# Eight-core layer kernel: group statistics joined in two steps, raw sums of the extra channels, spare matmuls before the second layer, first and last blocks in halves

## The diff under test

- Statistics: the aggregation over the first 11 (second layer: 12) columns of statistics is done early, group by group, in the load and in late blocks of the first layer (`join_early`); its result is written back as one record of statistics, and `finish` aggregates that record and the remaining columns. The mean goes to the matmul without a copy.
- Variance: ScalarE reads the variance from PSUM, and the Newton step is three instructions with their working rows in PSUM.
- Extra channels: the width sums of the values are taken from the raw data (`raw_extra_sums`) in the gap, and the mean is taken off afterwards through the bias of ScalarE's Square; the centring for the squares is moved from VectorE to GpSimd.
- In the second gap TensorE runs 13 matmuls of 128x512 on the band constants into s_ps and one more behind the variance (`warm_up`); nothing reads their result.
- Halves: the first block of each layer is centred, squared and cut in halves, with the transposition of the deviations between the two halves of its matmuls; the last block is cut, divided, added and stored in halves.

```diff
+EARLY = [11, 12]
+WARM_UP = [13, 1]
...
-        mean_ps, var_ps, turn_ps = den_ps[:, 0:GROUPS], den_ps[:, BANK:BANK + GROUPS], num_ps[:, 0:P]
+        mean_ps, var_ps, turn_ps = den_ps[:, 0:GROUPS], den_ps[:, BANK:BANK + GROUPS], den_ps[:, P:2 * P]
+        var_work = den_ps[:, BANK + GROUPS:BANK + 3 * GROUPS].rearrange("p (n k) -> p n k", n=2)
...
+        FIRST, ENDS, LAST = [0, NBLOCK], [0, NBLOCK, 2 * NBLOCK - 1], [2 * NBLOCK - 1]
+        def counted(q, halved):
+            return q + 1 + sum(p <= q for p in halved)
+        def counted_half(q, halved, b):
+            return counted(q, halved) - (1 - b if q in halved else 0)
+        def pieces(q, halved):
+            return [slice(0, 1), slice(1, 2)] if q in halved else [slice(0, 2)]
...
+                    for part in pieces(q, FIRST):
+                        segs = slice(part.start * PSEG, part.stop * PSEG)
+                        count = segs.stop - segs.start
+                        nc.gpsimd.tensor_tensor(centred[q % 2][:, segs, 0:n], rows[:, segs, 0:n],
+                                                mean_row[:, 0:n].unsqueeze(1).to_broadcast([P, count, n]),
+                                                ALU.subtract).then_inc(rows_centred, 1)
+                def centre_extra():
+                    pool.wait_ge(extra_kept, TILES)
+                    nc.gpsimd.tensor_scalar(extra_sq, extra_in, mean_row[:, P:P + 1], None, ALU.subtract
+                                            ).then_inc(extra_centred, 1)
...
+                    for part in pieces(q, LAST):
+                        segs = slice(part.start * PSEG, part.stop * PSEG)
+                        pool.wait_ge(weighed, q + (part.stop if q in LAST else 1))
+                        nc.gpsimd.tensor_tensor(rows[:, segs, 0:n], rows[:, segs, 0:n], ratio[:, segs, :],
+                                                ALU.subtract).then_inc(rows_out, 1)
...
+                    act.wait_ge(sums_given, 3 * layer + 2)
+                    nc.scalar.activation(var_work[:, 0, :], var_ps, ACT.Ln, bias=bias_var[:],
                                          scale=VAR_SCALE).then_inc(log_given, 1)
                     act.wait_ge(log_given, 2 * layer + 1)
-                    nc.scalar.activation(var_work[:, 2, :], var_work[:, 1, :], ACT.Exp, bias=bias_rstd[:],
+                    nc.scalar.activation(rstd_guess[:], var_work[:, 0, :], ACT.Exp, bias=bias_rstd[:],
                                          scale=-0.5).then_inc(log_given, 1)
...
                 def take_extra():
+                    act.wait_ge(raw_summed, HALVES)
+                    act.wait_ge(scales_ready, 1)
+                    one, mix = extra_scale[:, 0:1], extra_scale[:, 1:2]
                     for j in range(HALVES):
-                        act.wait_ge(extra_summed, HALVES + j + 1)
-                        nc.scalar.activation(extra_sq[:, j, :], extra_ps[1][j], ACT.Square,
-                                             scale=rstd_row[:, P:P + 1]).then_inc(extra_taken, 1)
+                        near_s, far_s = (extra_ps[1][j].rearrange("p (h e) -> p h e", e=EXTRA)[:, :, e]
+                                         for e in range(EXTRA))
+                        less, mixed_less = extra_scale[:, 2 + j:3 + j], extra_scale[:, 4 + j:5 + j]
+                        nc.scalar.activation(extra_add[1][:, :, j, 1], near_s, ACT.Square, bias=less, scale=one
+                                             ).then_inc(extra_taken, 1)
+                        nc.scalar.activation(extra_add[1][:, :, j, 0], near_s, ACT.Square, bias=mixed_less, scale=mix
+                                             ).then_inc(extra_taken, 1)
+                        nc.scalar.activation(far_num[:, j, :], far_s, ACT.Square, bias=mixed_less, scale=mix
+                                             ).then_inc(extra_taken, 1)
+                def copy_extra():
+                    near_d = extra_both(0, 0)
+                    act.wait_ge(extra_summed, HALVES)
+                    nc.scalar.activation(extra_add[0][:].rearrange("p h j e -> p j h e")[:, :, :, 1], near_d, ACT.Copy
+                                         ).then_inc(extra_copied, 1)
+                    nc.scalar.activation(extra_add[0][:].rearrange("p h j e -> p j h e")[:, :, :, 0], near_d, ACT.Copy,
+                                         scale=mix_col).then_inc(extra_copied, 1)
...
+                def finish_last(q):
+                    for b in range(2):
+                        act.wait_ge(den_done, 2 * q + b + 1)
+                        if b == 0:
+                            act.wait_ge(rows_out, q - RECIPS + 1)
+                        nc.scalar.activation(half_out(q, b), both_banks(den_ps, 1)[:, b, :], ACT.Ln,
+                                             bias=TINY * LN_SCALE, scale=LN_SCALE).then_inc(log_done, 1)
+                        act.wait_ge(log_done, 2 * q + b + 1)
...
+                def raw_extra_sums(jo):
+                    if jo == 0:
+                        pe.wait_ge(extra_kept, TILES)
+                    for ji in range(HALVES):
+                        last = nc.tensor.matmul(extra_ps[1][jo], band_w[:, 0, ji, jo * P:(jo + 1) * P],
+                                                extra_in[:, ji, :], start=(ji == 0), stop=(ji == HALVES - 1))
+                    last.then_inc(raw_summed, 1)
+                def warm_up(times):
+                    for _ in range(times):
+                        nc.tensor.matmul(s_ps[:, 0:BANK], band_w[:, 0, 0, 0:P],
+                                         band_w[:, 0, :, :].rearrange("p j w -> p (j w)"), start=True, stop=True)
                 def finish_sums(layer):
-                    for part, ps in ((0, mean_ps), (1, var_ps)):
+                    for part, (ps, lanes) in enumerate(((mean_ps, lane_mv[:, :, 0]), (var_ps, lane_dev[:, 1, :]))):
+                        if layer == 0 and part == 0:
+                            raw_extra_sums(0)
+                        elif part == 0:
+                            warm_up(WARM_UP[0])
                         pe.wait_ge(sums_asked, 3 * layer + part + 1)
-                        nc.tensor.matmul(ps, over_p[:], lane_dev[:, 2 * part, :], start=True, stop=True
-                                         ).then_inc(sums_given, 1)
+                        nc.tensor.matmul(ps, over_p[:], lanes, start=True, stop=True).then_inc(sums_given, 1)
+                    if layer == 0:
+                        raw_extra_sums(1)
+                    else:
+                        warm_up(WARM_UP[1])
...
-                    for n, data in enumerate((extra_sq, extra_in)):
-                        for jo in range(HALVES):
-                            for ji in range(HALVES):
-                                last = nc.tensor.matmul(extra_ps[n][jo], band_w[:, 1 - n, ji, jo * P:(jo + 1) * P],
-                                                        data[:, ji, :], start=(ji == 0), stop=(ji == HALVES - 1))
-                            last.then_inc(extra_summed, 1)
-
-                def squares_summed(q):
+                    for jo in range(HALVES):
+                        for ji in range(HALVES):
+                            last = nc.tensor.matmul(extra_ps[0][jo], band_w[:, 1, ji, jo * P:(jo + 1) * P],
+                                                    extra_sq[:, ji, :], start=(ji == 0), stop=(ji == HALVES - 1))
+                        last.then_inc(extra_summed, 1)
...
-                    squares_summed(start)
+                    squares_summed(start, [0])
                     turn_deviations(layer)
+                    squares_summed(start, [1])
                     rows_summed(start)
                     if layer == 0:
...
+                def join_early(layer, groups):
+                    columns = EARLY[layer]
+                    for k in groups:
+                        last = nc.vector.bn_aggr(lane_mv[:, k, :], stats[:, k, 0:6 * columns])
+                    if groups.stop == GROUPS - layer:
+                        link(last)
+                        joined = stats[:, :, 6 * columns - 3:6 * columns]
+                        count = float(columns * SEGS * CG)
+                        nc.vector.memset(joined[:, :, 0:1], count)
+                        nc.vector.tensor_copy(joined[:, :, 1], lane_mv[:, :, 0])
+                        link(nc.vector.tensor_scalar(joined[:, :, 2], lane_mv[:, :, 1], count, None, ALU.mult))
                 def finish(layer):
 
-                    n = GROUPS - layer
-                    for k in range(n):
-                        last = nc.vector.bn_aggr(lane_mv[:, k, :], stats[:, k, :])
-                    link(last)
+                    for k in range(GROUPS - layer):
+                        last = nc.vector.bn_aggr(lane_mv[:, k, :], stats[:, k, 6 * EARLY[layer] - 3:6 * COLUMNS])
+                    last.then_inc(sums_asked, 1)
                     mean_l, var_l = lane_mv[:, :, 0], lane_mv[:, :, 1]
```

(103 more changed lines are left out.)

89 lines of the change are left out of this document (44 added, 45 removed).

## The program it belongs to

```python
def conv(x):                       # box_sum: sliding sum, zero padded
    s = box_sum(x, 2, 5)                                   # 5 along the width
    num = box_sum(s * s, 3, 20)                            # 20 along the channels
    d = box_sum(box_sum(x * x, 2, 5), 3, 20)
    return nan_to_num(num / (d * norm))                    # norm: inside count per column

def _gn(v, G=32, eps=1e-5):        # groups of 12 channels
    m, s = mean(v, (H, W, group)), var(v, (H, W, group))
    return (v - m) / sqrt(s + eps)

x = x + conv(_gn(x))
x = x + conv(_gn(x))
```

## Baseline

| what | value |
|---|---|
| time before, median of 3 runs | 1080.72 us (1080.27 to 1081.88) |
| the profiled execution, its own time | 1079.82 us |
| span of its slowest core (of all: 1074.3 to 1078.0) | 1078.0 us |
| PE, PEld, DVE, ACT, POOL busy | 81%, 79%, 87%, 65%, 77% |
| chain that ended last | PE 57%, DVE 26%, DMA 9%, issue 4%, ACT 3%, POOL 1% |

### Profiler output for the unedited kernel

The page is one execution under the profiler, slowest core; times in us unless marked ns, Lnnn a source line. Parts: engine busy times, 40 slices in busy tenths (PEclk is TensorE's granted clock), DMA queues, the critical chain, the costliest instruction groups (busy, mean ns, idle before and its releaser), DMA issues.

```text
span 1078.0 us, 23121 instructions; the slowest of 8 cores (1074.3 to 1078.0 us)
## 1 busy us (share of the span) xinstructions
PE 869.3 (81%) x9498; PEld 854.5 (79%) x9498; DVE 941.4 (87%) x1126; ACT 697.1 (65%) x1176; POOL 827.7 (77%) x388
## 2 busy tenths in 40 slices
PE   0000489999999999999993888988989989899886
PEld 0000389999999999999992888888889888889886
DVE  4888768999999999999997999988998999998996
ACT  0000268888888888888871767766776767767674
POOL 0000169999999999999973888988889888888886
PEclk9999999999999999999996999999999999999998
DMA  9999001444444420000000043233334411111013
GB/s 286 339 339 336 10 2 81 163 162 162 162 162 162 162 82 2 2 2 2 2 2 0 2 162 148 114 143 142 112 151 162 162 82 82 81 82 81 36 48 162
DMA packets 9320, 123.30 MB, mean 114 GB/s; under 512 B 1152, under 2 KB 1408, under 8 KB 2048
## 3 DMA queue, kind: packets, MB, share of 16 engines
q1 hardware_dynamic: 9216, 121.82, 30.4%
HBM read 69.91 MB, written 51.90 MB: 113 GB/s over the span
## 4 chain that ended last, share of the span: by engine, by line
PE 57%; DVE 26%; DMA 9%; issue 4%; ACT 3%; POOL 1%; SPq 0%; POOLq 0%; DVEq 0%; ACTq 0%
PE t_ps L448 17%; PE s_ps L477 16%; PE num_ps L514 16%; DMA tile<-x_dram 9%; DVE extra_addnum L669 8%; PE den_ps L497 8%; DVE extra_addden L664 7%; DVE shared L624 3%; DVE den_ps L617 3%; DVE stats L552 2%; ACT top L346 2%; DVE lane_mv L560 1%; DVE mid L655 0%; SPq L228 0%; PE num_ps L433 0%
## 5 line engine op out<-in xcount | busy, mean ns | idle before, releaser
L274 POOL TENSOR_TENSOR centred<-tile,mean_row 128x1024 f32<-128x1024 f32 (+1 forms) x128 | 295.5, 2309 | 129.4 <-DVE mean_row L569 129.4
L282 POOL TENSOR_TENSOR tile<-tile,shared 128x960 f32<-128x960 f32 (+1 forms) x128 | 272.4, 2128 | 94.0 <-DVE shared L635 94.0
L289 POOL TENSOR_TENSOR low<-mid 128x1024 bf16<-128x1024 f32 (+1 forms) x128 | 272.0, 2125 | 23.3 <-DVE mid L655 23.3
L448 PE MATMUL t_ps<-band_w,square 128*128 128x130 f32 (+1 forms) x2048 | 255.4, 278 | 10.6 <-ACT square L336 6.5
L346 ACT ACTIVATE top<-t_ps,rvar_col 128x512 bf16<-128x512 f32 (+1 forms) x256 | 175.6, 687 | 135.2 <-PE t_ps L448 112.3
L514 PE MATMUL num_ps<-band_c,sT 128*128 128x120 f32 (+1 forms) x2048 | 252.4, 277 | 0.0
L448 PEld LDWEIGHTS t_ps<-band_w,square 128*128 128x128 f32 (+1 forms) x2048 | 242.1, 190 | 11.8 <-DVE mid L655 5.2
L514 PEld LDWEIGHTS num_ps<-band_c,sT 128*128 128x128 f32 (+1 forms) x2048 | 241.6, 194 | 0.0
L477 PE MATMUL s_ps<-band_w,centred 128*128 128x130 f32 (+1 forms) x1536 | 193.2, 278 | 0.0
L552 DVE BATCH_NORM_STATS2 stats<-tile 128x6 f32<-128x384 f32 (+3 forms) x357 | 166.8, 523 | 28.6 <-DMA tile<-x_dram 28.6
L655 DVE SCALAR_TENSOR_TENSOR mid<-t_ps,rvar_col,top 128x1024 f32<-128x1024 f32 (+1 forms) x128 | 163.8, 1279 | 28.0 <-ACT top L346 28.0
(11 more groups left out here) (57 smaller groups left out, 824.2 us busy)
## 6 DMA issues: line engine op xcount, KB each, us to landing
tile<-x_dram SPq DMA_DIRECT2D x23, 2112.0 KB, 30.6
out_dram<-tile SPq DMA_DIRECT2D x15, 2112.0 KB, 7.1
first_layer_out<-tile SPq DMA_DIRECT2D x8, 2112.0 KB, 15.3
tile<-first_layer_out SPq DMA_DIRECT2D x8, 2112.0 KB, 9.0
tile<-x_dram SPq DMA_DIRECT2D x2, 1056.0 KB, 43.7
out_dram<-tile SPq DMA_DIRECT2D x4, 528.0 KB, 2.7
band_w<-bands_w_dram SPq DMA_DIRECT2D x1, 512.0 KB, 42.3
band_c<-bands_c_dram SPq DMA_DIRECT2D x1, 114.0 KB, 34.2
```

The lines of the kernel that those rows point to most:

```text
L274: nc.gpsimd.tensor_tensor(centred[q % 2][:, :, 0:n], rows[:, :, 0:n], mean_row[:, 0:n].unsqueeze(1).to_broadcast([P, BSEG, n]), ALU.subtra ...
L282: nc.gpsimd.tensor_tensor(rows[:, :, 0:n], rows[:, :, 0:n], out_view(recip[q % RECIPS], layer).rearrange("p (s c) -> p s c", c=n), ALU.sub ...
L289: nc.gpsimd.tensor_tensor(low[q % 2][0:n, :], mid[q % 2][0:n, :], top_half(mid[q % 2][0:n, :]), ALU.subtract).then_inc(low_cut, 1)
L448: last = nc.tensor.matmul(t_ps[0:n, into:into + WN], square[q % 2][:, (2 * b + r) * HALVES + j, 0:n], band_w[:, 1, j, at:at + WN], start=( ...
```

## A guess before measuring

The two gaps and the tail were taken to bound the gain, the blocks between keeping their pace. 11 + 7.5 - 0.5 + 1.5 = 19.5 us, less 2 us for unseen waits, gave 1063.2 us, range 1057.5 to 1070.

## Timing with the edit

The kernel now needs 1.7% less time.

The changed kernel took 1063.12 us (median) against 1080.98 us before in the same comparison; the ratio is 0.9833, 95% interval 0.9814 to 0.9853. The profiled execution of it has a span of 1061.0 us on its slowest core (1057.7 to 1061.0), 17.0 us less than before.

The account below looks back on a forecast made before the run.

Parts of the forecast that it names:

- First gap: Ahead of the first layer's blocks: shorter aggregation, extra-channel work off the path, shorter stretch behind it; 11 us gained.
- The forecast delay of the statistics by 1.5 us: Before the first layer: early aggregations exceed VectorE's waits per tile, so its statistics end some 1.5 us later.
- the early joins, forecast at 1.4 us: Before the first layer: aggregation over 39 values instead of 102, less the later end of statistics; 1.4 us gained.
- The second raw sums: Before the first layer's first squares: extra-channel value sums at half clock stand in the way about 1.3 us.
- What the forecast gave to the extra channels and the t_ps behind them: Before the first layer: centring 2.86 us and matmuls 3.45 us leave the path, the stretch behind shrinks about 4.5 us.
- Second gap: Between the layers: shorter aggregation, no copy, halved centring, t_ps at full clock, low in halves; 7.5 us gained.
- Early joins, forecast to give back 0.5 us: Late first-layer blocks: early aggregations fill VectorE's 0.31 us of slack per block; the last gives back 0.5 us.
- Tail: End of the second layer: weighing ends 0.6 us earlier, adding and storing 0.9 us more; 1.5 us gained.
- 2 us set aside for waits of the starting pipeline: Whole sum: 2 us taken off the gain for waits of the starting pipeline that the forecaster couldn't see.
- The way to the other side: First-layer stretch or spare matmuls: clock falls to half for some 20 us; 1083 us with a lost first gap; slower 0.02.

## Looking back

### Why the prediction was right in its time, and where its steps were off

The forecast was 1063.2 us in a range of 1057.5 to 1070; 1063.1 us was measured. The main cause is that the stretches between the layers are chains of short dependent steps in which TensorE waits, and that the change takes steps and stalls out of them: on the slowest core the first gap became 11.1 us shorter (from the last statistics to block 4 53.0 us instead of 64.2) and the second 6.9 us (27.8 instead of 34.7). With the extra channels alone put back the kernel took 1069.7 us and the first gap was 6.9 us longer; with the early joins of the statistics alone taken out the kernel took 1065.9 us and the first gap was 2.9 us longer. Those two are 9.8 of its 11.1 us. The medians of the eight cores give nearly the same: 10.7 us gained, 5.8 and 3.7 us lost again. The agreement of the forecast with the time is in part luck: terms were off in both directions, and an allowance covered them.

- **First gap, forecast 11 us, measured 11.1, with other parts.** The aggregation took 2.24 us instead of 5.37, forecast 2.5. The forecast delay of the statistics by 1.5 us did not show: they ended at 112.58 us and before at 112.67 (medians of the cores 112.7 and 112.3, among cores that differ by 2 us). So the early joins, forecast at 1.4 us here, were worth 2.9. The second raw sums ran at half speed and held the first squares back by about 2 us, forecast 1.3. What the forecast gave to the extra channels and the t_ps behind them was 9.5 us net (2.86 + 3.45 + 4.5 - 1.3); with the extra channels alone put back 6.9 us were lost. The sum came out because one term was too small and the other too large. A product of 128x1 values (rvar_col) stood 1.5 to 1.7 us beside GpSimd's centring on three cores, the slowest one among them, and 0.16 us on the five others; the forecast had no term for it.
- **Second gap, forecast 7.5 us, measured 6.9, but for other reasons.** The sum gave 1.9 us to TensorE's clock and nothing to the variance steps. The clock was kept up and the first squares' sums ran at full speed (twice 1.12 us), but with the 14 spare matmuls taken out the gap was only 0.27 us longer and the kernel took 1062.9 us: rvar_col, the next step, stood 1.05 us beside GpSimd's centring in the changed kernel and ended 7.98 us after the last aggregation began, without the spare matmuls 8.01 us after it. With the variance steps alone put back in SBUF the gap was 3.55 us longer on the slowest core, of which 2.19 us is TensorE's wait on every core and the rest mostly slower sums behind it, which two of the eight cores do not show; by the medians it was 1.9 us, and the kernel took 1064.6 us, 1.5 more. Three instructions of 11 values took 0.82, 1.12 and 2.14 us instead of 0.17, each until one of GpSimd's centring instructions ended. This was to be read from the profile before, where two steps stood still beside GpSimd's centring (583.95 to 588.33 us):

```profile
584.56 1.62 DVE L579 TENSOR_SCALAR var_work<-var_work 128x11 f32<-128x11 f32 x1
586.22 2.14 DVE L584 TENSOR_TENSOR var_work<-var_work 128x11 f32<-128x11 f32 x1
```

The Trainium skill, page "SBUF — State Buffer", section "Who interferes with whom", has it that a VectorE instruction with two SBUF inputs contends with a GpSimd instruction that reads SBUF; the trace agrees for the two products, which ended at 573.18 and 575.36 us, GpSimd's centring instructions at 573.15 and 575.33. With the first blocks centred and cut whole 2.2 us of the gap were lost. Undone one at a time the four parts cost 9.0 us on the slowest cores (3.0, 3.55, 2.2 and 0.27) against 6.9 us gained. By the medians of the whole way from block 4 to the second layer's start it is 5.4 us (0.8, 1.9, 2.2 and 0.5) against 4.6, so they overlap, and by how much is not shown closely.

- **Early joins, forecast to give back 0.5 us, gave back 2.1.** This is the term of the sum that was off most on the losing side. The ten aggregations inside the blocks cost nothing: the blocks kept before's pace to 0.01 us until the last of them. The loss was the write-back behind it, a copy of 11 values that stood 1.44 us beside GpSimd's addition; TensorE then waited 2.76 us, its granted clock fell from 1.00 to 0.50, and the last block's sums ran at half speed. With those three instructions moved to the head of the last aggregation the way from block 4 to that aggregation was 1.75 us shorter and the kernel took 1060.3 us, 2.8 less, of which 0.7 us is a first gap that was shorter on that core without the move's doing.
- **Tail, forecast 1.5 us**, measured 1.4: 10.06 us from the last block's first den_ps to the end instead of 11.45. This part was not undone alone. The whole stretch from the second layer's start is only 1.05 us shorter from slowest core to slowest core, but 1.9 us by the medians of the eight cores (464.2 instead of 466.1), so the blocks between lost nothing.
- **2 us set aside for waits of the starting pipeline.** No such waits were found; what used the allowance up was the write-back, 1.6 us more than its term, and the second gap, 0.65 us less than its term.
- **The way to the other side**, a clock that falls elsewhere for want of the pause, did not come: the cores' mean granted clock was 0.985 to 0.989 instead of 0.975 to 0.980, and the 13 spare matmuls ran at full speed (11.17 us).

That the two gaps gave the time is shown, and so are the largest parts, by putting them back one at a time. The 1.3 us of the first gap that neither of its two parts accounts for (11.14 - 6.88 - 2.92) was not traced to one part.

### What to carry to other kernels

In a gap between two stages list every instruction whose duration is far above that of its twins of the same shape. Here each step of 1 to 11 values that took 0.8 to 2.1 us instead of 0.17 stood beside a GpSimd instruction and ended with it. Moving one of its operands to PSUM brought it to 0.18 us, and moving the write-back of the statistics to a moment when GpSimd rests took 2 us off the way from block 4 to the second layer. One such step, rvar_col, is still on the slowest core's chain in both gaps, and what its removal would bring was not tried. Small bookkeeping put into a full loop costs what it delays at its very place, not its busy time: ten aggregations of 0.46 us in ten blocks were free, one stalled copy of 11 values cost 2.1 us. Spare matmuls ahead of a gap pay only if the step behind the faster sums can use the time; here it could not, and they brought 0.3 us. And where eight cores run the same program, compare the medians of their stretches and not the slowest cores alone: the variance steps looked worth 3.55 us on the slowest core and were worth 1.9 by the medians.

### What the hardware showed that was not expected

- In the last block of the first layer TensorE waited 2.76 us and its granted clock then fell from 1.00 to 0.50, 2.4 to 1.2 GHz; num_ps behind it took 3.08 us against 1.94 a block earlier. The Trainium skill, page "TensorE: Matmul & The Clock Gate", section "What's actually happening", has the array at 1.2 GHz when idle and at 2.4 GHz when busy; the trace agrees, with matmuls of twice the length behind the wait. All eight cores show it, with 2.37 to 3.64 us for that num_ps. So a stall on another engine can be paid twice, once in waiting and once in the slower sums behind it. It is not paid on every core: with the variance steps put back TensorE waited 2.19 us on all eight, and s_ps then took 3.67 us instead of 1.94 on three of them and 1.94 on two.
- In the first gap the granted clock is shown as 1.00 from 114 to 120 us in the changed kernel, while four records of 512 columns took 3.76 us; behind s_ps eight of the same shape took 3.60 us. In the run with the write-back moved the clock is shown as 0.50 at 116 to 118 us with records of about the same length (3.41 us for the four). There the length of a matmul tells its speed and the clock's row does not.
- In one execution the cores reach full speed in the first gap at different moments, and the gap is not equally long on them. In the changed kernel the first eight records of t_ps took 1.16 us on three cores and 1.83 to 1.94 us on three others, and from the last statistics to block 4 it was 51.5 us on the first three and 53.0 us on the others, where rvar_col stood still as well. One core with slow records (1.87 us) and no such stall had 52.3 us, so each of the two is worth some 0.7 us.
- In the changed kernel ScalarE's square of the extra channels reads the raw values and writes over the buffer that GpSimd's centring (2.84 us) has just filled; it waits for that centring until 121.7 us all the same. So nothing reads the centred values, and these squares are formed from values whose mean has not been taken off, unlike in the kernel before. What it would be worth to leave the centring out was not tried.
